# First pass of a graph network kernel: the gathered groups' one-hots made on ScalarE instead of VectorE

## The chip, the cores and the metric

The kernel runs on one core of one Trainium2 chip. The metric is the device time of one execution in microseconds (us). The core has five engines with a queue of instructions each: PE (TensorE, matrix products), DVE (VectorE), ACT (ScalarE), POOL (GpSimd) and SP (SyncE, which here only issues transfers). They run side by side and wait for one another on semaphores; an engine works through its own queue in order.

## The reference, cut to what matters

A layer norm and two graph layers over 12500 nodes of 128 features and 400000 edges, sorted by destination. The first pass, which the change touches, is the sum of `h[src]` over the edges of each destination, and the number of edges of each:

```python
def _sage_conv(h, src, dst, W_l, W_r, b, num_nodes):
    msg = h[src]
    agg = jax.ops.segment_sum(msg, dst, num_segments=num_nodes)
    deg = jax.ops.segment_sum(jnp.ones_like(dst, dtype=h.dtype), dst, num_segments=num_nodes)
    agg = agg / jnp.maximum(deg, 1.0)[:, None]
    return agg @ W_l + h @ W_r + b
...
h = jnp.maximum(_layernorm(x, axis=-1), 0.0)
out = relu(_sage_conv(h, src, dst, W1_l, W1_r, b1, 12500))
out = _sage_conv(out, src, dst, W2_l, W2_r, b2, 12500)
x = x + out + h
# then a second norm and a message layer over the same edges, and out is x plus it
```

## The kernel before, in words

The program runs stages one after the other: set-up, norm, **first pass** (`first_pass`, L854), first hop, second pass, second hop, message pass, output. Each ends in a barrier. The change lies in the first pass alone, which stands at about 232 to 2610 us of the span.

The first pass sums `h` over the edges in two ways that run interleaved.

- **Dense part.** The edges of the nodes with most edges are cut into tiles of 128 edges and 41 blocks (`PARTS`, L37: 3 blocks of part 1, 5 of part 2, 9 of part 3, 24 of part 4). A block has a *count phase* and an *apply phase*. In the count phase DVE makes two one-hots in fp16 per tile (`row_hot`, L986, and `key_hot`, L987, in a ring of KR = 4 tiles), PE multiplies them (L1049) into one of two PSUM buffers `build`, two to five tiles to a *unit*, and ACT evicts each unit to `counts` (L1108). Unit `gi` on PE waits for the eviction of unit `gi - 2` (L1041). In part 4 a block has 12 units of 2 tiles. When the last unit is evicted, ACT issues the store of `counts` to HBM (`count_tab`, 3.2 MB, L1119), and PE runs the apply phase: 100 products of `counts` with the table of `h` in SBUF (L1064). ACT copies the sums (L1126), PE merges them (L1079), DVE adds them into `agg`.
- **Sparse part.** The other edges form 318 *groups* of 640 edges (T = 5 tiles). For each group SP loads its indices (`idx`, L895), POOL gathers the rows of `h` by five indirect transfers (L712, called in `gather`, L919), DVE makes the group's one-hot `hot` in fp32 (`mark`, L939: one instruction, L706, that subtracts the window's base from the destinations and compares with `iota_w`, 128 x 320 elements), ACT copies it to fp16 (`halve`, L1094), PE counts with the fp16 one-hot (`count_tiles`, L722) and sums the rows with the fp32 one (`sum_tiles`, L717), DVE takes count and sums out of PSUM bank 6 (`keep`, L949). The rows, indices and one-hots have three buffers (R3); the load of `idx` for group `p` waits until group `p - 3` is summed (L893), and the gather waits for `idx`.

`shares` (L845) sets the order on every engine by hand: groups are dealt out between the units of the count phase (`before` of them; in part 4 three, behind units 3, 7 and 11) and between the ten parts of the apply phase (`after`; in part 4 three). 12 groups are left for the end. On DVE, `sparse` (L943) marks the next group and then keeps the one before. On ACT, `more` (L1112) halves the next group behind the same unit's eviction; behind the last unit that stands ahead of the store's issue.

## Time and profile before

| what | us |
|---|---|
| median of 3 runs (8995.82 to 8999.34) | 8997.44 |
| profiled execution's own time | 9003.28 |
| its span | 9001.3 |
| first pass, from its first work to the end of the last block | 232 to 2536.9 |

The span is the stretch from the first to the last instruction in the trace; the rest of the execution's time lies around it. Busy time of an engine does not count its waits. "Idle before" in a row is the time in which the engine stood still just ahead of such an instruction, and the releaser is what ended it. A matrix product appears twice, as weight load (PEld) and as matmul (PE); the granted clock (PEclk) is a share of TensorE's full 2.4 GHz. An indirect transfer's row on POOL is the time in which POOL prepares it, not that of the transfer.

### The profile page before, as it was taken

How to read it: one execution, taken by the hardware profiler on the slowest of the kernel's cores; microseconds unless marked ns; L12 is line 12 of the kernel's file. 1: busy time of each engine (PE TensorE's matmuls, PEld its weight loads, DVE VectorE, ACT ScalarE, POOL GpSimd, SP SyncE). 2: the span in 40 equal slices, each digit the busy share in tenths (PEclk: the TensorE clock that was granted, in tenths of full speed). 3: DMA queues.
4: the chain of work that ended last, by engine and by line, in shares of the span. 5: the costliest groups of instructions: out<-in, count | busy, mean ns of one | idle time of the engine just before them, and what ended most of it. 6: DMA issues, size and time to landing. Idle time of an engine off the chain costs nothing. (4 is left out here: it accounts for less than half of the span.)

```text
span 9001.3 us, 156131 instructions
## 1 busy us (share of the span) xinstructions
PE 7822.6 (87%) x44932; PEld 5771.7 (64%) x44932; DVE 4514.7 (50%) x12940; ACT 2120.4 (24%) x3391; POOL 6402.7 (71%) x6520
## 2 busy tenths in 40 slices
PE   3899889898967777777776999999999999999999
PEld 2444445555555455555545788888888888888888
DVE  7666454444422222222224566665666556666663
ACT  3222222333323222222222111111111112111112
POOL 3777777777756777777773677777777777777773
PEclk8899999999978888888886788988888889888888
DMA  4222333333335555555543222222222222222222
GB/s 159 77 88 86 108 91 120 118 117 117 116 97 163 133 135 134 135 134 134 135 121 96 65 58 58 58 58 58 58 58 58 58 58 58 58 58 58 58 58 86
DMA packets 655564, 830.52 MB, mean 92 GB/s; under 512 B 403024, under 2 KB 453921, under 8 KB 649425
## 3 DMA queue, kind: packets, MB, share of 16 engines
q0 software_dynamic: 202080, 414.26, 17.5%
q10 hardware_dynamic: 151834, 300.84, 10.5%
q1 hardware_dynamic: 301526, 114.06, 5.1%
q8 instruction: 43, 0.70, 0.0%
q14 instruction: 81, 0.66, 0.0%
HBM read 620.97 MB, written 207.61 MB: 92 GB/s over the span
## 5 line engine op out<-in xcount | busy, mean ns | idle before, releaser
L712 POOL DMA_INDIRECT arena<-up_tab,edge_i x3125 | 2948.8, 944 | 977.8 <-issue 932.5
L712 POOL DMA_INDIRECT rows<-h_tab,idx x1590 | 1741.8, 1095 | 634.0 <-issue 460.5
L712 POOL DMA_INDIRECT rows<-o_tab,idx x1590 | 1520.7, 956 | 489.8 <-issue 470.2
L1572 PEld LDWEIGHTS psum<-onehot,arena 128*128 128x128 f32 x12500 | 1646.6, 209 | 290.6 <-issue 100.2
L1572 PE MATMUL psum<-onehot,arena 128*128 128x64 f32 x12500 | 1612.7, 289 | 47.0 <-DVE arena L1618 46.7
L717 PE MATMUL psum<-hot,rows 128*128 128x64 f32 x6380 | 982.8, 310 | 727.4 <-DMA rows<-o_tab,idx 314.4
L717 PEld LDWEIGHTS psum<-hot,rows 128*128 128x128 f32 x6380 | 913.7, 223 | 840.4 <-issue 826.9
L1562 PE MATMUL psum<-M,work 128*128 128x256 f32 (+1 forms) x3750 | 1037.0, 422 | 0.0
L1562 PEld LDWEIGHTS psum<-M,work 128*128 128x128 f32 x3750 | 791.9, 226 | 298.1 <-issue 189.9
L1352 PE MATMUL psum<-arena 128*128 128x384 bf16 x4100 | 933.4, 387 | 7.9 <-DMA arena<-count_tab 7.9
L1049 PE MATMUL psum<-key_hot,row_hot 128*128 128x500 f16 (+2 forms) x3070 | 734.5, 359 | 107.6 <-DVE key_hot L987 75.4
L1597 ACT ACTIVATE work<-psum,MB 128x384 f32<-128x384 f32 x625 | 363.2, 581 | 1793.5 <-PE psum L1543 1788.6
L1064 PE MATMUL psum<-arena 128*128 128x385 bf16 x4100 | 757.7, 345 | 0.0
L1643 DVE TENSOR_TENSOR arena<-arena,psum 128x480 f32<-128x480 f32 x625 | 407.1, 651 | 660.3 <-DMA arena<-up_tab,edge_i 659.8
L1352 PEld LDWEIGHTS psum<-arena 128*128 128x128 f16 x4100 | 476.0, 119 | 337.1 <-issue 182.0
L1601 ACT ACTIVATE work<-psum,MB 128x384 f32<-128x384 f32 x625 | 363.2, 581 | 1387.2 <-PE psum L1550 1387.2
L987 DVE TENSOR_SCALAR key_hot<-iota_k,keys 128x1000 f16<-128x1000 f16 (+2 forms) x1535 | 689.8, 449 | 0.0
L1108 ACT ACTIVATE arena<-psum 128x1000 f16<-128x1000 f32 (+2 forms) x539 | 497.8, 942 | 647.6 <-PE psum L1049 645.2
L1543 PE MATMUL psum<-embT,M 40*128 40x128 f32 x3750 | 639.8, 309 | 11.8 <-DMA embT<-emb_tab 11.8
L730 DVE TENSOR_TENSOR arena<-arena,psum 128x64 f32 (+1 forms) x720 | 162.3, 225 | 913.4 <-PE psum L717 501.0
L1550 PE MATMUL psum<-work,M 128*128 128x384 f32 x1250 | 608.1, 573 | 0.7 <-ACT work L1597 0.7
L1064 PEld LDWEIGHTS psum<-arena 128*128 128x128 f16 x4100 | 407.1, 102 | 304.9 <-issue 60.8
(227 smaller groups left out, 8069.3 us busy)
## 6 DMA issues: line engine op xcount, KB each, us to landing
count_tab<-arena ACTq DMA_DIRECT2D x41, 3200.0 KB
arena<-count_tab ACTq DMA_DIRECT2D x410, 320.0 KB
arena<-up_tab,edge_i POOLq DMA_INDIRECT x3125
rows<-h_tab,idx POOLq DMA_INDIRECT x1590
rows<-o_tab,idx POOLq DMA_INDIRECT x1590
root_tab<-slot_c SPq DMA_DIRECT2D x50, 256.0 KB, 2.2
arena<-root_tab SPq DMA_DIRECT2D x50, 256.0 KB, 2.9
emb_tab<-turned ACTq DMA_DIRECT2D x125, 100.0 KB
```

What stands on the lines that cost most here:

```text
L712: pool.indirect_dma_start(out=to[:, D * t:D * (t + 1)], out_offset=None, in_=tab, in_offset=bass.IndirectOffsetOnAxis(ap=nodes[:, t:t + 1] ...
L717: last = nc.tensor.matmul(to[:, 0:W], rows[:, D * t:D * (t + 1)], hot[:, t, :], start=(t == 0), stop=(t == T - 1))
L987: nc.vector.tensor_scalar(key_hot[:, k % KR, 0:H * part.width], iota_k[:, 0:H * part.width], keys[:, 0, k:k + 1], None, ALU.is_equal).then ...
L1049: last = nc.tensor.matmul(to[:, i, 0:half], row_hot[:, k % KR, :], key_hot[:, k % KR, half * i:half * (i + 1)], start=(t == 0), stop=(t == ...
L1064: last = nc.tensor.matmul(bank[4][:, 0:HP - 1], counts[:, h, :], parts[:, h, 0:HP - 1], start=(h == 0), stop=(h == H - 1))
L1108: nc.scalar.activation(counts[:, :, part.width * gi:part.width * (gi + 1)].rearrange("p (a h) j -> p a h j", a=2), build[gi % 2][:, :, 0:h ...
L1352: last = nc.tensor.matmul(bank[2 + side][:, 0:3 * D], counts[:, h, :], parts[:, h, 0:3 * D], start=(h == 0), stop=(h == H - 1))
L1543: last = nc.tensor.matmul(psum_1[:, P * j:P * (j + 1)], M0[:, j, :], embT[:, q % S, :], start=True, stop=True)
L1550: nc.tensor.matmul(psum_2, M1[:, :], hidden1, start=True, stop=True).then_inc(pre2, 1)
L1562: last = nc.tensor.matmul(to[:, 2 * D * j:2 * D * j + n], hidden2[:, P * j:P * (j + 1)], M2[:, 0:n], start=False, stop=(j != 0))
L1572: last = nc.tensor.matmul(sums[:, W * half:W * (half + 1)], msgs[:, q % S, MP * t + D * half:MP * t + D * (half + 1)], onehot[:, q % S, t, ...
L1643: nc.vector.tensor_tensor(m[:, :, 2:8:2, :], v_row, y, ALU.mult).then_inc(product_made, 1)
```

## The change

For a sparse group DVE's one instruction and ACT's copy are replaced by eight instructions on ACT: `place` (one activation of 128 x 5: base minus destination), `distances` (five activations of 128 x 64, one for each tile: the absolute value of `iota_w` plus that place), and `ones_of` twice (128 x 320: the positive part of one minus the distance, once to fp16 and once to fp32). Distances of whole numbers are whole, so the result is the same one-hot. Between the three steps ACT waits for its own results (`placed_at`, `far_made`). PE waits for `onehot_made`, which now comes from the last of the eight; `halved` is still counted, and nothing waits for it. DVE's `mark` is gone, and `sparse` on DVE is `keep` alone. ACT now waits for the group's indices itself.

```diff
+        def place(to, nodes, base):
+            return nc.scalar.activation(to, nodes, ACT.Identity, bias=base, scale=-1.0)
+        def distances(to, places):
+            for t in range(T):
+                last = nc.scalar.activation(to[:, t, :], iota_w[:, :], ACT.Abs, bias=places[:, t:t + 1])
+            return last
+        def ones_of(to, distance):
+            return nc.scalar.activation(to, distance, ACT.Relu, bias=unit[:, :], scale=-1.0)
...
-                        def mark(p, j, r):
-                            dve.wait_ge(idx_in[j % R3], r * 16 + 16)
-                            onehot_of(hot[:, j % R3], idx[:, j % R3, 1], sparse_base[:, ds(p, 1)]).then_inc(onehot_made, 1)
                         def sparse(p, j, r):
-                            if not (isinstance(p, int) and p == SG - 1):
-                                mark(p + 1, j + 1, r + (j % R3 == R3 - 1))
                             if begun(p):
                                 keep(p - 1, (j - 1) % R3)
...
-                            pe.wait_ge(halved, p + 1)
+                            pe.wait_ge(onehot_made, p + 1)
...
-                        def halve(p, j):
+                        def mark(p, j, r):
                             if isinstance(p, int) and p == SG:
                                 return
-                            act.wait_ge(onehot_made, p + 1)
-                            nc.scalar.activation(hot_half[:, j % R3], hot[:, j % R3], ACT.Copy).then_inc(halved, 1)
+                            act.wait_ge(idx_in[j % R3], r * 16 + 16)
+                            place(places[:, :], idx[:, j % R3, 1], sparse_base[:, ds(p, 1)]).then_inc(placed_at, 1)
+                            act.wait_ge(placed_at, p + 1)
+                            distances(far, places).then_inc(far_made, 1)
+                            act.wait_ge(far_made, p + 1)
+                            ones_of(hot_half[:, j % R3], far[:, :, :]).then_inc(halved, 1)
+                            ones_of(hot[:, j % R3], far[:, :, :]).then_inc(onehot_made, 1)
...
                             def more(j):
-                                halve(p + (j + 1), j + 1)
+                                mark(p + (j + 1), j + 1, r + (j + 1) // R3)
```

ACT's queue before, at the end of the count phase in part 4's loop: evictions (L1108), the copies of a one-hot (L1098), the store of `counts`:

```order
L1104 REGISTER_ALU
L1108 ACTIVATE arena<-psum 128x100x10
L1104 REGISTER_ALU
L1108 ACTIVATE arena<-psum 128x100x10
L1097 REGISTER_ALU
L1098 ACTIVATE hot_half<-hot 128x320
L1118 ISA
L1119 ISA
L1119 DMA count_tab<-arena 128x12800
```

The same place now (the eviction is L1122, the store L1133, `place` L713, `distances` L718, `ones_of` L723):

```order
L1118 REGISTER_ALU
L1122 ACTIVATE arena<-psum 128x100x10
L1106 ISA
L713 ISA
L713 ACTIVATE places<-idx,sparse_base 128x5
L1108 REGISTER_ALU
L718 ACTIVATE far<-iota_w,places 128x64 x5
L723 ACTIVATE hot_half<-far,unit 128x320
L723 ACTIVATE hot<-far,unit 128x320
L1132 ISA
L1133 ISA
L1133 DMA count_tab<-arena 128x12800
```

Eight activations stand where one stood, between two evictions as well as between the last eviction and the store.

DVE's queue before, behind a unit in part 4's loop: a tile's one-hots (L986, L987), then the mark (L706) and the first row of the keep (L955):

```order
L986 TENSOR_SCALAR row_hot<-iota_k,keys 128x128
L987 TENSOR_SCALAR key_hot<-iota_k,keys 128x1000
L706 ISA
L706 SCALAR_TENSOR_TENSOR hot<-idx,sparse_base,iota_w 128x320
L954 REGISTER_ALU
L955 COPY seen<-psum 64x1
```

The same place now (a tile's one-hots are L996 and L997, the keep begins at L965):

```order
L991 REGISTER_ALU
L996 TENSOR_SCALAR row_hot<-iota_k,keys 128x128
L997 TENSOR_SCALAR key_hot<-iota_k,keys 128x1000
L960 REGISTER_ALU
L965 COPY seen<-psum 64x1
```

The two rows of L706 are gone from DVE, and the keep follows the tile at once.

## Rows read from the trace of the kernel before

**Rows 1.** The page, part 1: busy us, share of the span, instructions

```profile
PE 7822.6 (87%) x44932; PEld 5771.7 (64%) x44932; DVE 4514.7 (50%) x12940; ACT 2120.4 (24%) x3391; POOL 6402.7 (71%) x6520
```

**Rows 2.** Busy time by stretch: part 2, part 4, two blocks, one store

```profile
core 0: us, PE busy (x) PEld busy (x) DVE busy (x) ACT busy (x) POOL busy (x), PEclk, DMA share, GB/s
518.80:876.70 357.90, 327.13 (x1896) 172.68 (x1895) 222.74 (x883) 87.79 (x130) 260.72 (x225) 0.95 0.30 89
...
1443.70:2536.90 1093.20, 982.99 (x6025) 574.57 (x6022) 526.84 (x1964) 350.45 (x456) 771.42 (x720) 0.96 0.37 116
...
1992.80:2035.10 42.30, 39.36 (x252) 23.19 (x251) 21.80 (x82) 14.60 (x19) 28.68 (x26) 1.00 0.37 119
2035.10:2084.90 49.80, 43.23 (x252) 25.45 (x251) 22.39 (x82) 14.61 (x19) 35.92 (x35) 0.90 0.36 113
...
2055.50:2066.00 10.50, 7.09 (x46) 4.06 (x46) 0.84 (x4) 0.47 (x1) 6.68 (x8) 0.98 0.97 357
```

**Rows 3.** Instruction groups by form, 232 to 2537 us: busy, mean ns, idle before

```profile
L712 POOL DMA_INDIRECT rows<-h_tab,idx x1535 | 1688.9, 1100 | 617.3 <-issue 444.9 <-DMA idx<-in_edge_cols 172.3
...
L717 PE MATMUL psum<-hot,rows 128*128 128x64 f32 x3060 | 428.3, 290 | 140.9 <-DMA rows<-h_tab,idx 140.6
```

**Rows 4.** The same for part 4 alone, 1443.7 to 2536.9 us

```profile
L712 POOL DMA_INDIRECT rows<-h_tab,idx x720 | 772.0, 1072 | 321.9 <-issue 205.6 <-DMA idx<-in_edge_cols 116.4
...
L717 PE MATMUL psum<-hot,rows 128*128 128x64 f32 x1440 | 195.8, 284 | 39.4 <-DMA rows<-h_tab,idx 39.3
...
L706 DVE SCALAR_TENSOR_TENSOR hot<-idx,sparse_base,iota_w 128x320 f32<-128x320 int32 x144 | 78.2, 543 | 227.4 <-DMA idx<-in_edge_cols 227.4
L1098 ACT ACTIVATE hot_half<-hot 128x320 f16<-128x320 f32 x144 | 67.0, 465 | 326.7 <-DVE hot L706 320.6 <-issue 6.1
```

**Rows 5.** ACT in order of time, a count phase of part 4: start, length

```profile
2047.34 1.91 ACT L1108 ACTIVATE arena<-psum 128x1000 f16<-128x1000 f32 x2 [0.39 <-PE psum L1049]
2049.13 0.46 ACT L1098 ACTIVATE hot_half<-hot 128x320 f16<-128x320 f32 x1
...
2055.18 0.34 ACTq L1119 DMA_DIRECT2D count_tab<-arena  x1
```

**Rows 6.** PE in order of time, the same block

```profile
2048.12 0.32 PE L722 MATMUL psum<-one_half,hot_half 128*64 128x1 f16 x5
2048.37 1.33 PE L717 MATMUL psum<-hot,rows 128*128 128x64 f32 x10
...
2052.08 1.90 PE L1049 MATMUL psum<-key_hot,row_hot 128*128 128x500 f16 x8 [0.44 <-ACT arena L1108]
2053.91 0.32 PE L722 MATMUL psum<-one_half,hot_half 128*64 128x1 f16 x5
...
2066.28 2.37 PE L717 MATMUL psum<-hot,rows 128*128 128x64 f32 x10 [3.69 <-DMA rows<-h_tab,idx]
```

**Rows 7.** ACT in order of time in the norm stage: activations with per-partition operands

```profile
129.19 0.30 ACT L488 ACTIVATE rstd<-mean_var,eps 128x4 f32<-128x4 f32 x1
129.74 1.65 ACT L645 ACTIVATE arena<-arena,shift,rstd 128x128 f32<-128x128 f32 x4 [0.24 <-DVE shift L613]
131.56 0.63 ACT L548 ACTIVATE arena<-arena 128x512 f32 x1 [0.17 <-ACT arena L645]
```

**Rows 8.** All groups of ACT by form, for one activation's mean ns

```profile
L645 ACT ACTIVATE arena<-arena,shift,rstd 128x128 f32<-128x128 f32 x100 | 41.1, 482 | 10.3 <-DVE shift L613 10.2
```

**Rows 9.** POOL in order of time, a count phase of part 2

```profile
677.81 5.17 POOL L712 DMA_INDIRECT rows<-h_tab,idx  x1 [0.30 <-issue]
683.28 0.94 POOL L712 DMA_INDIRECT rows<-h_tab,idx  x1 [0.30 <-issue]
```

**Rows 10.** DVE in order of time, the same stretch

```profile
682.44 0.41 DVE L987 TENSOR_SCALAR key_hot<-iota_k,keys 128x800 f16<-128x800 f16 x1
682.78 0.54 DVE L706 SCALAR_TENSOR_TENSOR hot<-idx,sparse_base,iota_w 128x320 f32<-128x320 int32 x1
683.24 0.14 DVE L955 COPY seen<-psum 64x1 f32<-64x1 f32 x1
```

More of the change, by code:

```diff
@@ L152, in program @@
         zeros = sb("zeros", [P, 1])
-        eps = sb("eps", [P, 1])
+        eps, unit = sb("eps", [P, 1]), sb("unit", [P, 1])
         bn6, mean_var = sb("bn6", [P, S, NK, 6]), sb("mean_var", [P, S, NK, 2])
@@ L277, in _ @@
                     pool.memset(eps[:, :], LN_EPS)
+                    pool.memset(unit[:, :], 1.0)
                     pool.memset(ones_rows[:, :], 1.0)
@@ L871, in first_pass @@
                 hot_half = tile("hot_half", [P, R3, T, W], F16)
+                far, places = tile("far1", [P, T, W]), tile("places1", [P, T])
                 inner = ExitStack()
@@ L875, in first_pass @@
                 idx_in, rows_in = [sig.one(f"idx_in{q}") for q in range(R3)], [sig.one(f"rows_in{q}") for q in range(R3)]
-                halved = sig.one("halved")
+                halved, placed_at, far_made = sig.some("halved", "placed_at", "far_made")
                 set_up, onehot_made, summed, seen_copied, added, hots_made, listed = sig.some(
@@ L998, in more @@
                                 sparse(p + j, j, r + j // R3)
-                            if not begun(b):
-                                mark(0, 0, 0)
                             shares(part.groups, part.before, make, more)
@@ L1112, in more @@
                             def more(j):
-                                halve(p + (j + 1), j + 1)
+                                mark(p + (j + 1), j + 1, r + (j + 1) // R3)
                             if not begun(b):
-                                halve(0, 0)
+                                mark(0, 0, 0)
                             shares(part.groups, part.before, evict, more)
@@ L1129, in _ @@
                         for p in range(IN_BLOCKS, SG):
-                            halve(p + 1, p + 1)
+                            mark(p + 1, p + 1, (p + 1) // R3)
                         act.wait_ge(stored, 16 * DB)
```

## The prediction, as it was put on record before the result was known

> **What bounds the kernel now.** I read the page's part 1 first: PE is busy 87% of the span, DVE 50%, ACT 24% and POOL 71% [rows 1]. That would make a move from DVE to ACT look harmless on both ends, but these are means over stages, and the change lives in one. So the second view is busy time by stretch, cut at the ends of the merging products that close the four parts [rows 2]. In part 2 PE is busy for 327.1 of 357.9 us, in part 4 for 983.0 of 1093.2 us. POOL is as close to its end as PE: the 720 gathers of part 4 are busy for 772 us, and between two of them POOL stands still for about 0.3 us that nothing in the profile releases (205.6 us over them all) [rows 4]. 772 + 206 + 116 (waits for indices) is the whole part. So two chains run side by side, PE's products and POOL's gathers, and whichever falls behind sets the pace.
>
> The third view is two blocks of part 4. One takes 42.3 us at a granted clock of 1.00, the next 49.8 us at 0.90 with the same 252 products [rows 2]. In the longer one PE waits 3.69 us for gathered rows [rows 6], and the ten summing products behind the wait take 2.37 us instead of the 1.33 us that they take earlier in that block. The wait stands where the store of `counts` has the DMA engines at a busy share of 0.97 [rows 2]: gathers that POOL prepares while the store runs land only when it is done. A gather prepared before the store does not hurt. Over part 4 the sum of this is 1093.2 - 24 x 42.3 = 78 us, half of it waits for rows (39.3 us [rows 4]), the rest products at half clock (the 1.2 GHz level) behind them and other small waits. Parts 1 to 3 hold another 140.6 - 39.3 = 101 us of waits for rows [rows 3, 4].
>
> The fourth view is the order of time in a count phase. Between two groups of part 4 PE spends 2053.91 - 2048.12 = 5.79 us [rows 6], of which 0.44 us is a wait for ACT's eviction. ACT has idle time there, but evicts strictly in step: two evictions take 1.91 us, and the copy 0.46 us stands right behind the fourth [rows 5].
>
> **The change, part by part.** *ACT's new work.* An activation of 4 elements with a per-partition operand takes 0.30 us, one of 128 elements with two of them 0.482 us, and four such in a row 1.65 us, so the next begins (1.65 - 0.48) / 3 = 0.39 us after the one before, 0.09 us ahead of its end [rows 7, 8]. The step from 4 to 128 elements with one operand more is 0.18 us; the copy of 320 elements without such an operand takes 0.465 us [rows 4]. From these I estimate 0.29 us for `place`, 0.34 us for one distance (0.25 us from start to start) and 0.55 us for one of the two `ones_of` (0.46 us from start to start). A wait of ACT for its own result cost 0.17 us of idle time [rows 7]; there are two. One mark: 0.29 + 0.17 + 4 x 0.25 + 0.34 + 0.17 + 2 x 0.46 = 2.9 us, I take 2.83 with waits at 0.14. Bounds: 2.7 us if the distances follow each other more closely, 3.8 us if the registers and the index wait of each step add 0.3 us. It replaces 0.37 us of ACT's queue. Over 318 groups that is 780 us more on ACT, most of it beside PE's apply phases, where ACT has nothing else to do.
>
> *Where it is not hidden.* In part 4 two of a block's three marks stand between evictions. Take the end of unit 3 on PE as zero. ACT ends eviction 3 at 1.1 us; the mark goes from 1.0 to 3.83; eviction 4 ends at 4.83. PE does the group (1.65 us with its listing product about 1.85) and units 4 and 5 (some 1.9 us [rows 6]) by 3.7 us, and then must wait for eviction 4 before unit 6. Units 6 and 7 follow at 4.85 to 6.78. The distance between groups becomes 6.78 us instead of 5.79: 0.99 us for each of 2 x 24 marks, **+48 us**. Bounds: 41 us at a mark of 2.7, 94 us at 3.8. The third mark stands behind the last eviction and delays no product. In parts 1 and 2 a unit takes PE longer (4 or 5 tiles) and has a shorter eviction, so the same sum leaves slack; in part 3 the slack is about zero, at most 0.2 us for each of 36 marks, 7 us, which I keep for the range.
>
> *What leaves DVE.* 318 instructions of 0.543 us (0.46 us from start to start, [rows 10]). In the count phases of parts 1 and 2 DVE works without a gap and sets PE's pace there; 3 x 8 + 5 x 5 = 49 marks stand in them: 49 x 0.46 = 22 us if nothing else is late. What is late next is POOL, whose busy time with its 0.3 us gaps fills these parts (260.7 + 225 x 0.3 = 328 of 357.9 us in part 2 [rows 2]). I take half, **-11 us**, and 0 and -22 as ends. DVE also no longer waits for indices (227.4 us in part 4 [rows 4]), which was beside PE's apply phases and gains nothing by itself.
>
> *The store moves.* It stands behind the last mark in ACT's queue and is issued while the last instruction of that mark runs [rows 5], so it comes 2.83 - 0.46 = 2.4 us later behind the last eviction. In part 4 the count phase is also 2.0 us longer. POOL gets 4.4 us more to prepare the first apply group's rows ahead of the store. In the block of [rows 6] the store was issued at 2055.18 us and POOL finished the five gathers of that group some 2 us into it; of the 24 blocks those that suffer missed by no more than about 5 us. DVE, now waiting for PE and ACT in part 4, also leaves POOL more room. I expect most of the 78 us of part 4 to go and keep 12: **-66 us**, with 0 and -78 as ends. In parts 1 to 3 a later store cuts both ways: a group that now gets through before it saves its wait, one that is still caught waits 2.4 us longer, as PE arrives when it did. 17 blocks x 2.4 = +41 us at worst; half of the 101 us of waits, -50, at best; I take **0**.
>
> Sum: 48 - 11 - 66 + 0 = -29, with the rounding -30 us. The profiled execution took 9003.3 us, 5.8 us more than the median of the runs, so it would become 8973, and the median 8997.4 becomes **8967 us**.
>
> **A rule that speaks against the change.** The gather prepared at 677.81 us took 5.17 us, not 0.94, while DVE made one fp16 one-hot after the other; it ended 0.2 us into DVE's mark, and the next took 0.94 us within mark and keep [rows 9, 10]. The mark is therefore a time in which POOL gets on, and it goes away. The Trainium skill, page "SBUF — State Buffer", section "Who interferes with whom", says the same in general: a VectorE instruction in a two-port mode locks GpSimd out for its whole length, while one with two SBUF inputs stands only against GpSimd's reads. By that rule a shorter opening is a loss to POOL; the trace agrees in the row of 5.17 us.
>
> **The rivals.** *ACT becomes the bound and the gathers stay late.* The point is a mark above 3.4 us, or gathers in part 4 that stay as late as they are. For it: ACT's chain has two waits for itself and eight starts. Against it: the count phase's own growth gives POOL the time. At 3.4 us the 48 marks cost 75 us; with a third of part 4's 78 us gone and the 11 us on DVE the sum is +38: 9035 us. *POOL loses its opening.* In parts 1 and 2 (60 gathers in each of 3 blocks, 45 in each of 5) DVE streams one-hots without the mark's 0.46 us. If half of the 49 marks had let one more gather through, each would now wait for the next keep, some 5 us, of which perhaps a third reaches PE: 25 x 5 / 3 = +41, less 18 us in part 4: 9020 us. *The store catches the same gathers later.* In all 17 blocks of parts 1 to 3 +41, against -18 in part 4 and -11 on DVE: +12, 9009 us, no change to speak of. *The idle PE drops its clock.* Part 4's new waits are some 1.1 us each, and the 0.44 us of now left the clock full [rows 6]; behind 3.69 us it had fallen. A drop behind a third of 48 waits at about 1.5 us each would be +24 on the forecast: 8991.
>
> **How the numbers follow.** What this kernel's measurement can tell from no change is about 0.2%, 18 us. The forecast, with an own range of 8925 to 8979, gets 0.50; ACT as bound 0.14; POOL's opening 0.10; the same gathers caught 0.18; the clock 0.08. Faster by more than 0.2% is the forecast and a little of the last: 0.52. No change is the third rival, the clock, and parts of the others: 0.25. Slower: 0.23. The low end adds -78 instead of -66, -22 instead of -11 and some of the -50: 8925. The high end is just above the first rival: 9040.
>
> **What would show it.** In the changed profile a mark on ACT of 2.7 to 3.1 us from `place` to the second `ones_of`; 6.6 to 7.0 us between the groups of part 4's count phases, with PE's wait put down to ACT's eviction; blocks of part 4 all near 44.3 us, part 4 at about 1075 us; waits for gathered rows in part 4 under 10 us; parts 1 and 2 some 11 us shorter together. The forecast is wrong if the wait behind a mark is over 1.6 us, if blocks of part 4 still differ by 5 us or more, or if gathers in parts 1 and 2 take longer on POOL in the mean than now.

## The result, and the profile after

The changed kernel takes **8895.3 us** (median of 4 runs, 8887.7 to 8911.8) against 8996.6 us (4 runs): ratio 0.989, interval 0.9877 to 0.9903, 101 us less. The forecast was 8967 us, a gain of 30; its range ended at 8925. The profiled execution went from 9003.3 to 8894.8 us.

The page's part 1 of the changed kernel, to hold against [rows 1]:

```profile
PE 7731.8 (87%) x44932; PEld 5726.1 (64%) x44932; DVE 4378.1 (49%) x12622; ACT 2774.9 (31%) x5617; POOL 6235.1 (70%) x6521
```

ACT has 655 us more, DVE 137 less, as a move between them must show. The unexpected figure is POOL's: 168 us less busy time with the same gathers. Busy time by stretch says where: first parts 1 and 3 of the kernel before (parts 2 and 4 are in [rows 2]), then the four parts of the changed kernel.

```profile
core 0: us, PE busy (x) PEld busy (x) DVE busy (x) ACT busy (x) POOL busy (x), PEclk, DMA share, GB/s
233.28:518.79 285.51, 248.53 (x1525) 140.72 (x1526) 192.86 (x821) 58.12 (x102) 221.46 (x187) 0.91 0.27 80
...
876.72:1443.70 566.98, 486.43 (x2908) 281.40 (x2907) 294.79 (x1087) 146.13 (x198) 434.36 (x404) 0.93 0.33 100
```

```profile
233.13:505.22 272.09, 243.85 (x1525) 138.47 (x1526) 176.75 (x785) 135.84 (x362) 204.44 (x188) 0.93 0.29 84
505.22:826.73 321.51, 308.12 (x1896) 168.00 (x1895) 205.39 (x838) 180.53 (x445) 223.52 (x222) 0.99 0.32 98
826.73:1372.27 545.54, 478.07 (x2908) 285.29 (x2907) 261.17 (x1006) 310.70 (x765) 401.20 (x409) 0.92 0.34 105
1372.27:2438.26 1065.99, 955.10 (x6025) 563.07 (x6022) 471.66 (x1820) 650.07 (x1471) 698.05 (x721) 0.98 0.37 119
```

Parts 1 to 4 became 13, 36, 21 and 27 us shorter. Part 4 was forecast at -18 us; parts 1 to 3, forecast at -11 together, gave -71. There POOL is busy for 829 us instead of 917, and PE for 1030 instead of 1062; the granted clock rose in parts 1 and 2 (0.91 to 0.93, 0.95 to 0.99) and not in part 3 (0.93 and 0.92).

The groups by form over the blocks (first two rows) and in part 4 alone (third), to hold against [rows 3, 4]:

```profile
L727 POOL DMA_INDIRECT rows<-h_tab,idx x1537 | 1527.1, 994 | 678.5 <-issue 453.2 <-DMA idx<-in_edge_cols 225.3
...
L732 PE MATMUL psum<-hot,rows 128*128 128x64 f32 x3060 | 421.5, 287 | 65.9 <-DMA rows<-h_tab,idx 65.9
...
L732 PE MATMUL psum<-hot,rows 128*128 128x64 f32 x1440 | 191.3, 280 | 0.0
```

A gather takes 0.99 us on POOL instead of 1.10. PE's waits for rows fell from 140.6 to 65.9 us, in part 4 from 39.3 to nothing. In what follows a *long gather* is one of 2.5 us or more on POOL: the kernel before has 43 in its first pass, the changed one 2.

### The profile page after: what moved, and what is told of

Same layout as the page of the kernel before. It is cut to its first block and busy times, and to the rows that moved or that the text cites. A ratio compares the mean times of both kernels' runs of the same rounds, so it can differ in the third digit from the quotient of the medians.

```text
span 8893.0 us, 158293 instructions
## 1 busy us (share of the span) xinstructions
PE 7731.8 (87%) x44932; PEld 5726.1 (64%) x44932; DVE 4378.1 (49%) x12622; ACT 2774.9 (31%) x5617; POOL 6235.1 (70%) x6521
## 5 line engine op out<-in xcount | busy, mean ns | idle before, releaser
L727 POOL DMA_INDIRECT rows<-h_tab,idx x1590 | 1577.1, 992 | 694.7 <-issue 467.0
L732 PE MATMUL psum<-hot,rows 128*128 128x64 f32 x6380 | 962.3, 305 | 664.8 <-DMA rows<-o_tab,idx 342.5
L732 PEld LDWEIGHTS psum<-hot,rows 128*128 128x128 f32 x6380 | 888.3, 218 | 777.2 <-issue 764.9
L1072 PE MATMUL psum<-arena 128*128 128x385 bf16 x4100 | 727.5, 335 | 0.0
L997 DVE TENSOR_SCALAR key_hot<-iota_k,keys 128x1000 f16<-128x1000 f16 (+2 forms) x1535 | 704.0, 459 | 0.0
L1366 PEld LDWEIGHTS psum<-arena 128*128 128x128 f16 x4100 | 471.8, 118 | 332.2 <-issue 172.0
L1122 ACT ACTIVATE arena<-psum 128x1000 f16<-128x1000 f32 (+2 forms) x539 | 491.5, 936 | 392.6 <-PE psum L1057 392.0
L1057 PEld LDWEIGHTS psum<-key_hot,row_hot 128*128 128x128 f16 x3070 | 247.5, 98 | 557.3 <-issue 429.1
```

Of the source, the lines that this page charges most:

```text
L727: pool.indirect_dma_start(out=to[:, D * t:D * (t + 1)], out_offset=None, in_=tab, in_offset=bass.IndirectOffsetOnAxis(ap=nodes[:, t:t + 1] ...
L732: last = nc.tensor.matmul(to[:, 0:W], rows[:, D * t:D * (t + 1)], hot[:, t, :], start=(t == 0), stop=(t == T - 1))
L997: nc.vector.tensor_scalar(key_hot[:, k % KR, 0:H * part.width], iota_k[:, 0:H * part.width], keys[:, 0, k:k + 1], None, ALU.is_equal).then ...
L1057: last = nc.tensor.matmul(to[:, i, 0:half], row_hot[:, k % KR, :], key_hot[:, k % KR, half * i:half * (i + 1)], start=(t == 0), stop=(t == ...
L1072: last = nc.tensor.matmul(bank[4][:, 0:HP - 1], counts[:, h, :], parts[:, h, 0:HP - 1], start=(h == 0), stop=(h == H - 1))
L1122: nc.scalar.activation(counts[:, :, part.width * gi:part.width * (gi + 1)].rearrange("p (a h) j -> p a h j", a=2), build[gi % 2][:, :, 0:h ...
```

## The experiments

Two theories. **D**: what pays is that DVE's mark is gone, which makes POOL's gathers shorter. **S**: what pays is that the store of `counts` comes later. One view sums all runs: parts 1 to 3 together and part 4 by the profiled execution (cut at the ends of the merging products), and the long gathers. Each ratio is against runs of the kernel before made beside it (their medians were 8992 to 9005 us), so rows made at different times are best compared by ratio. The profiled execution is one of the runs behind the median, and in three rows it lies well off it: 30 us above for "mark on DVE too", 21 us above for "count phases only", 32 us below for "split, dummy of two operands".

| kernel | median us | ratio to before, interval | parts 1-3 | part 4 | long |
|---|---|---|---|---|---|
| before | 8992 to 9005 | 1 | 1210 | 1093 | 43 |
| changed | 8895.3 | 0.989, 0.9877-0.9903 | 1139 | 1066 | 2 |
| changed, store earlier | 8915.4 | 0.9914, 0.9896-0.9931 | 1151 | 1068 | 2 |
| before, store later | 9003.9 | 1.0012, 1.0002-1.0021 | 1208 | 1101 | 41 |
| before, no mark | 8924.8 | 0.9926, 0.9905-0.9947 | 1145 | 1076 | 0 |
| changed, mark on DVE too | 8939.2 | 0.993, 0.9914-0.9947 | 1191 | 1071 | 31 |
| changed, dummy of two operands | 8967.7 | 0.9969, 0.9958-0.9979 | 1215 | 1066 | 32 |
| changed, dummy of one operand | 8934.5 | 0.9931, 0.9908-0.9954 | 1186 | 1066 | 6 |
| before, split store | 8896.0 | 0.9891, 0.9869-0.9913 | 1168 | 1028 | 27 |
| changed, split store | 8864.0 | 0.986, 0.9835-0.9884 | 1106 | 1066 | 2 |
| the same, a fifth of the gathers left out | 8768.9 | 0.9746, 0.9729-0.9762 | 1026 | 1064 | 2 |
| split, dummy of two operands | 8948.2 | 0.9948, 0.9931-0.9964 | 1158 | 1063 | 32 |
| split, dummy of one | 8916.3 | 0.9903, 0.9886-0.9919 | 1151 | 1067 | 6 |
| split, dummy of one, as long as the mark | 8936.2 | 0.9936, 0.9915-0.9956 | 1176 | 1065 | 34 |
| split, dummy of two, count phases only | 8930.9 | 0.9925, 0.99-0.995 | 1178 | 1066 | 40 |
| split, dummy of two, apply phases only | 8872.6 | 0.9862, 0.9838-0.9885 | 1119 | 1066 | 0 |
| split, ScalarE's mark in parts 1-3 only | 8832.7 | 0.9811, 0.9795-0.9827 | 1113 | 1024 | 7 |

### The store's time against the mark's leaving DVE

The changed kernel with the store issued ahead of the last mark of a count phase:

```diff
-shares(part.groups, part.before, evict, more)
+shares(part.groups, part.before, evict, lambda j: None if j == part.before - 1 else more(j))
...
-for j in range(part.before, part.before + part.after):
+for j in range(part.before - 1, part.before + part.after):
```

> The changed kernel with one thing moved: ACT issues the store of counts right behind the last eviction, ahead of the count phase's last mark, as the kernel before did. Theory S (the gain of parts 1 to 3 comes from the later store, which lets gathered rows through before it): the gathers of the first apply group are caught again, about +6 us in each of 5 blocks of part 2 and +1 to +3 us in the rest, so some 30 to 60 us back: 8925 to 8955 us, waits for rows in part 2 again near 18 us. Theory D (it comes from VectorE, which no longer holds up POOL or PE): within 12 us of the changed kernel's 8895, gathers on POOL still at 0.97 to 1.1 us in the mean.

The kernel before with six activations ahead of the store:

```diff
+for i in range(6):
+    nc.scalar.activation(filler[:, i], spread(iota_w...), ACT.Copy)
```

> The kernel before with six activations of 128 x 320 that write nothing anybody reads on ACT between the last eviction's wait and the store, about 2.3 us, so that the store is issued as late as in the changed kernel; VectorE still makes the one-hots. Theory S: parts 1 to 3 gain what the changed kernel gained there, some 40 to 70 us, and part 4 up to 40: 8900 to 8955 us. Theory D: gathers stay as slow on POOL (1.10 us in the mean) and are caught as before, only 2.4 us later: within 15 us of 8997 or up to 40 us slower.

The kernel before without DVE's mark (one static one-hot, ACT's copy stays and waits for the indices):

```diff
-dve.wait_ge(idx_in[j % R3], r * 16 + 16)
-onehot_of(hot[:, j % R3], idx[:, j % R3, 1], ...).then_inc(onehot_made, 1)
...
+act.wait_ge(idx_in[j % R3], r * 16 + 16)
```

> The kernel before without VectorE's mark: the fp32 one-hots are made once ahead of the loop and stay (so sums and counts are those of fixed one-hots), ACT still copies them to fp16 for each group, behind its index wait; the store is as early as before. Theory D: VectorE's part alone brings the gain and part 4 pays nothing on ACT: parts 1 to 3 some 60 to 75 us shorter, part 4 30 to 75 us, so 8850 to 8910 us, gathers at 1.0 us in the mean. Theory S: only the 11 us that the prediction gave to VectorE: 8980 to 8995 us.

The changed kernel with DVE's mark put back beside ACT's, whose fp32 one-hot goes to a spare tile:

```diff
+onehot_of(hot[:, j % R3], idx[:, j % R3, 1], ...).then_inc(onehot_made, 1)
...
-ones_of(hot[:, j % R3], far[:, :, :]).then_inc(onehot_made, 1)
+ones_of(hot_spare[:, :, :], far[:, :, :]).then_inc(halved, 1)
```

> The changed kernel with VectorE's mark put back beside it: VectorE makes the fp32 one-hot as before, ACT still runs all eight activations (its fp32 one goes to a tile that nobody reads), the store as late as in the changed kernel. Theory S: the gain of parts 1 to 3 stays and part 4 pays 48 us on ACT: 8900 to 8930 us. Theory D: parts 1 to 3 as slow as before or slower; part 4 gains by its longer count phase alone: 8970 to 9040 us, gathers near 1.1 us in the mean in parts 1 and 2.

The later store alone gains nothing (+0.12%), and taken from the changed kernel it costs 20 us, 12 of them in parts 1 to 3; 8915 us lies between the ranges of the two theories. Without the mark parts 1 to 3 fall by 66 us and the long gathers are gone; with it put back 52 us and 31 long gathers return (44 us by the median of the whole). Theory D carries parts 1 to 3; the store's time is worth something only where gathers are quick. Both times of theory D missed their ranges all the same: without the mark part 4 fell by 17 us and not by 30 to 75, so the whole came to 8925 us instead of 8850 to 8910; with the mark put back parts 1 to 3 stayed 19 us below the kernel before, and the whole came to 8939 instead of 8970 to 9040.

### Why a mark on DVE costs POOL

The changed kernel with a dummy on DVE in the mark's place, on static data, result unused; once the mark's own operation (two operands from SBUF), once a minimum (one operand):

```diff
+onehot_of(busy[:, j % R3], busy_in[:, :], iota_p[:, 0:1])
```

> The changed kernel, with a dummy instruction on DVE where the mark stood: the same subtract-and-compare over 128x320 elements with the same two operands from SBUF, but on static data, so that it waits for no index list, and into a tile that nobody reads. Three theories of why POOL's row gathers got faster. Theory P (the mark's two operands from SBUF stood in POOL's way): long gathers come back (2.5 us or more: over 20, where the kernel before had 43, the changed kernel 2 and the kernel with DVE's mark put back 31), POOL's mean gather is about 1.05 us, and the time is 8925 to 8950, near the 8939 of the kernel with the mark put back. Theory W (the mark's wait for the index list held DVE and what is behind it): long gathers stay under 5, the time within 8890 to 8910. Theory T (0.54 us of DVE's time for each group, whatever runs in it): the time as under theory P, and the next kernel, with another instruction of like length, shows the same.

```diff
+nc.vector.tensor_reduce(busy_least[:, j % R3, :], spread(iota_w...), axis=AX.X, op=ALU.min)
```

> The changed kernel, with a dummy instruction on DVE where the mark stood: a minimum over 128x320 elements, one operand from SBUF, into a tile that nobody reads, about as long as the mark or a little shorter (DVE's time for a group within 0.2 us of the kernel before). Theory P (two operands from SBUF): few long gathers (under 5), POOL's mean gather at or under 1.01 us, the time within 8890 to 8912. Theory T (DVE's time alone): long gathers over 20 and 8925 to 8950, as the kernel with the two-operand dummy. Theory W (the wait for the index list): under 5 long gathers in both.

The wait for indices is out: neither dummy has it, and both cost. Two operands gave 32 long gathers and one gave 6, which looked like the second operand. But the one-operand dummy cost 39 us all the same, and it was shorter, 0.472 us against 0.54. So it was run again at the mark's length, with the split store of the next section. DVE's rows of that dummy, of the short one and of the two-operand one, up to 2380 us:

> The changed kernel with the split store and the dummy of one operand from SBUF on DVE, over 128x384 elements instead of 320, so that it is as long as the mark was (about 0.54 us; the shorter one took 0.47 us and cost 52 us in the median). If its length on DVE is what makes gathers long: over 20 long gathers and the time of the two-operand dummy, 8935 to 8960. If the second operand from SBUF is: under 10 long gathers, POOL's mean gather in part 3 at or under 1.01 us, the time 8910 to 8935.

```diff
-spread(iota_w..., [P, T, W])
+spread(iota_w..., [P, T + 1, W])
```

```profile
L961 DVE TENSOR_REDUCE busy_least<-iota_w 128x6 f32<-128x384 f32 x294 | 158.4, 539 | 0.0
```

```profile
L961 DVE TENSOR_REDUCE busy_least<-iota_w 128x5 f32<-128x320 f32 x298 | 140.5, 472 | 0.0
```

```profile
L707 DVE SCALAR_TENSOR_TENSOR busy<-busy_in,iota_p,iota_w 128x320 f32<-128x320 int32 x296 | 158.8, 537 | 0.0
```

At 0.539 us one operand gives 34 long gathers and 8936 us, as two give 32 and 8948. The second operand is not needed: 0.067 us more of DVE's time per group turned 6 long gathers into 34. The phases, with the two-operand dummy on the split store (for the apply phases alone the condition is `not counting`):

```diff
-if not (isinstance(p, int) and p == SG - 1):
+if not (isinstance(p, int) and p == SG - 1) and counting:
```

> The changed kernel with the split store and the dummy of two operands from SBUF on DVE, only in the count phases. In all phases it cost 84 us in the median (8948 against 8864) and 49 in parts 1 to 3 of the profiled execution (1158 against 1106). Theory N (the count phases, where DVE streams tiles without a gap, are where its time and POOL's openings are scarce): nearly all of the loss stays, parts 1 to 3 at 1145 to 1160, long gathers (2.5 us or more) over 20. Theory A (the gathers are hurt wherever the dummy runs): less than two thirds of the loss, parts 1 to 3 under 1140.

> The same with the dummy only in the apply phases and behind the blocks. Theory N: within 10 us of the kernel without a dummy, parts 1 to 3 at 1100 to 1116, long gathers under 8. Theory A: parts 1 to 3 at 1120 to 1140, gathers in part 3 at 1.02 us or more.

In the count phases alone it costs 72 us of parts 1 to 3, in the apply phases alone 12. In both it cost 52 (the expectation has 49), less than the sum, but two of these profiled executions lie off their medians. By the medians, against 8864 us, the three cost 67, 9 and 84 us. What a long gather looks like: POOL and DVE in order of time, a count phase of part 3, kernel before.

```profile
1029.45 3.58 POOL L712 DMA_INDIRECT rows<-h_tab,idx  x1 [0.30 <-issue]
1029.47 0.24 DVE L986 TENSOR_SCALAR row_hot<-iota_k,keys 128x128 f16<-128x128 f16 x1
1029.63 0.47 DVE L987 TENSOR_SCALAR key_hot<-iota_k,keys 128x1000 f16<-128x1000 f16 x1
...
1031.68 0.53 DVE L706 SCALAR_TENSOR_TENSOR hot<-idx,sparse_base,iota_w 128x320 f32<-128x320 int32 x1
1032.14 0.14 DVE L955 COPY seen<-psum 64x1 f32<-64x1 f32 x1
...
1033.34 0.94 POOL L712 DMA_INDIRECT rows<-h_tab,idx  x1 [0.30 <-issue]
```

The same in a count phase of part 3 of the changed kernel:

```profile
1014.93 0.94 POOL L727 DMA_INDIRECT rows<-h_tab,idx  x1 [0.30 <-issue]
1015.32 0.25 DVE L996 TENSOR_SCALAR row_hot<-iota_k,keys 128x128 f16<-128x128 f16 x1
1015.48 0.64 DVE L997 TENSOR_SCALAR key_hot<-iota_k,keys 128x1000 f16<-128x1000 f16 x1
1016.04 0.23 DVE L996 TENSOR_SCALAR row_hot<-iota_k,keys 128x128 f16<-128x128 f16 x1
1016.18 0.94 POOL L727 DMA_INDIRECT rows<-h_tab,idx  x1 [0.30 <-issue]
```

In the first, four tiles (a `row_hot` and a `key_hot` each) stand back to back at 0.55 us each and the gather ends in what follows them. In the second, the gather ends beside a `key_hot` of 0.64 us instead of 0.47: here DVE is the one held. Over the 43 long gathers of before DVE was idle for 1.8% of their length, and every one of them ended beside a mark or the one-hots of a keep. What lets a gather through between two one-hots in one kernel and not in the other is not settled; that 0.067 us tips it suggests an order of arrival, which no run here isolates. The Trainium skill, page "SBUF — State Buffer", section "Who interferes with whom", says of a VectorE instruction in a two-port mode that whoever issues first holds the ports it shares with GpSimd for the whole instruction, and that issue order and not the shape of the operation decides who blocks. Both stretches are compatible with that, with a gather of 3.58 us in one and a `key_hot` of 0.64 us in the other; no run here shows which instruction held the ports.

### The store in pieces

`counts` goes out as 128 rows of 25.6 KB; during the store the trace shows 16 such packets in each microsecond and next to no others. Laid out with its ten pieces outermost, the same bytes go in packets of 2560 bytes:

```diff
-count_tab = table("count_tab", [DB, P, H // PH, PH * BW], F16)
+count_tab = table("count_tab", [DB, H // PH, P, PH * BW], F16)
```

> The changed kernel with the table of counts laid out with its 10 pieces outermost, so that the store of a block's counts goes in pieces of 2560 bytes and not of 25.6 KB for each partition; the same bytes, the same place in the program. Theory S (the store holds all 16 DMA engines in long pieces, and the gathers and index loads that are issued in it land behind it): gathers land during the store, the waits of the apply phases for rows in parts 1 to 3 (56 us in the changed kernel) shrink to under 25, and the time is 8840 to 8875. Rival B (the store takes the same bandwidth in any pieces, and smaller pieces cost it time): the store takes longer than 9 us, the waits stay at 45 to 60 us, the time is 8885 to 8910. Rival R (the pass that reads the table again pays for the other layout): the first pass gains as under theory S, and the rest of the program is over 10 us longer.

> The kernel before with the same other layout of the table of counts, its store in pieces of 2560 bytes. Theory S with theory P (the gathers of the kernel before are held by DVE's mark, the store being a second cause that shows only where gathers are quick): a small gain, 8975 to 8993. If the store is the whole of it, the gain is that of the changed kernel with the same layout, 25 to 55 us: 8940 to 8970. If the pieces don't matter: 8990 to 9000.

The kernel before gains 97 us by this, as much as by the whole change, where 0 to 18 were expected; the changed kernel gains 31. PE in order of time at the first apply group, behind a store issued at 1979.74 us, to hold against the last of [rows 6]:

```profile
1984.91 1.98 PE L1064 MATMUL psum<-arena 128*128 128x385 bf16 x11
1986.82 0.32 PE L722 MATMUL psum<-one_half,hot_half 128*64 128x1 f16 x5
1987.07 1.33 PE L717 MATMUL psum<-hot,rows 128*128 128x64 f32 x10
```

The store still runs (busy share of the DMA engines 1.06 from 1986 to 1988; a packet counts whole where it starts), but the rows are there and the wait of 3.69 us is gone. The Trainium skill, page "DMA: Bandwidth & Descriptors", section "Queues, rings and completion order", says that a DMA engine takes its queues in turn and drains a whole packet before it switches. The trace agrees: packets of 0.1 us instead of 1.0 us let the others land. The stages behind the first pass, where the table is read back, took 10 and 2 us more; that is within the 18 us by which they differ among the profiled executions of all these kernels.

The four kernels of mark and store make a square. Parts 1 to 3: 1210 (before), 1139 (change), 1168 (split), 1106 (both); the change gives -71 or -62 and the split -42 or -33, nearly additive. Part 4:

```profile
1402.75:2430.50 1027.75, 955.25 (x6024) 560.40 (x6022) 539.17 (x1964) 351.21 (x456) 735.05 (x723) 0.99 0.39 124
```

```profile
1340.05:2406.31 1066.26, 957.54 (x6024) 562.93 (x6022) 464.90 (x1820) 650.40 (x1471) 699.95 (x721) 0.98 0.38 119
```

The first is before with the split store: 1093.2 - 1027.8 = 65 us of starvation gone. The second is the changed kernel with it: 38.5 us longer, the price of ACT's marks alone. With the long-piece store the change pays 38 and cures 65: 1093 + 38 - 65 is the 1066 that it has.

### What bounds parts 1 to 3

POOL's row for part 3, in order: before, changed, changed with split store, changed with the short one-operand dummy.

```profile
L712 POOL DMA_INDIRECT rows<-h_tab,idx x404 | 434.6, 1076 | 132.8 <-issue 118.2 <-DMA idx<-in_edge_cols 14.6
```

```profile
L727 POOL DMA_INDIRECT rows<-h_tab,idx x409 | 401.6, 982 | 144.4 <-issue 118.9 <-DMA idx<-in_edge_cols 25.5
```

```profile
L727 POOL DMA_INDIRECT rows<-h_tab,idx x408 | 397.2, 973 | 126.4 <-issue 116.1 <-DMA idx<-in_edge_cols 10.3
```

```profile
L727 POOL DMA_INDIRECT rows<-h_tab,idx x407 | 404.2, 993 | 172.6 <-issue 116.1 <-DMA idx<-in_edge_cols 56.6
```

The "issue" share is 0.3 us for each gather and falls on every one, so POOL's cost of a gather is its length plus 0.3. In part 3 of the kernel before that is 553 of 567 us: POOL is full, though its busy share reads 77%. Shorter gathers then pass to the time as far as POOL stays full: -33 us of busy time, +11 of waits for indices, -21 for the part. Over all kernels the same holds. Of the changes of 50 us or more in POOL's busy time over parts 1 to 3, against the changed kernel with the same store, each came back as 0.8 to 1.05 us of these parts per us: before (also with the later store), the mark put back, the two-operand dummy (both stores and count phases alone), before with the split store, and the long one-operand dummy. The short dummy stands out, with 21 to 22 us more of gathers and 44 to 47 us more of time.

A direct test leaves out one gather of five, and its transfer with it:

```diff
-for t in range(T):
+for t in range(n):          # n = T - 1 in the first pass
```

> The changed kernel with the store in pieces of 2560 bytes, and of each group's five row gathers in the first pass only four (the fifth tile holds zeros, so that a fifth of the sparse edges is left out of the sums). Theory C (in parts 1 and 3 POOL's gathers are the bound: in part 3 45 of them in a block, each 0.97 us and 0.30 us to the next, are 57.2 us of the block's 58.2): with 36 gathers part 3's blocks fall to PE's own work, about 54 to 55 us (523 us to 485 to 500), part 1 falls from 266 to 245 to 256, parts 2 and 4 stay within 5 us of 316 and 1066, and the whole is 8810 to 8835 against 8864. Rival B (PE or its clock is the bound in all parts, and the waits for rows only the store): parts 1 and 3 fall by less than 8 us together, the whole is 8850 to 8864.

```profile
794.84:1259.98 465.14, 445.53 (x2908) 268.26 (x2907) 261.26 (x1006) 308.86 (x765) 312.32 (x324) 1.00 0.37 111
```

Part 1 falls by 21 us, part 3 by 58 (23 to 38 were expected), parts 2 and 4 by 1 and 2. The whole came to 8769 us instead of 8810 to 8835; the groups behind the blocks gained another 12 us. PE's share of part 3's 58 is 28 us: without waits the clock is granted at 1.00 (2.4 GHz throughout), with them at 0.94, a mean over 2.4 GHz and stretches at 1.2 GHz. So with the waits went 28 us beyond their own length. The two other dummies on the split store:

> The changed kernel with the store in pieces of 2560 bytes and the dummy of two operands from SBUF on DVE in the mark's place. Theory C with theory P: POOL's mean gather rises to 1.05 to 1.10 us in part 3, and its length passes to the blocks: 405 gathers by 0.1 us are 40 us there, part 1 some 7 us, part 2 0 to 15; the whole is 8900 to 8925. If the dummy cost in the kernel with the long-piece store came by the collision with the store alone, the whole is 8864 to 8880.

> The changed kernel with the store in pieces of 2560 bytes and the dummy of one operand from SBUF on DVE. With the store in long pieces it cost 39 us though the gathers stayed short: DVE's tiles came later (26.6 us against 14.5 in part 3), and POOL stood 56.6 us for index lists there against 25.5. Theory C: with POOL the bound at 0.98 + 0.30 us for a gather and the store out of its way, DVE's time is hidden: the waits for index lists in part 3 stay under 15 us, part 3 is under 535 (523 without the dummy), the whole 8864 to 8885. Theory T (DVE's time is a cost of its own): 8890 to 8910.

The first has longer gathers in part 3 (405 x 0.08 us, measured +32 for the part). Its span in the profiled execution, 8914 us, lies where it was expected; the median of its runs, 8948 (8916 to 8967), lies above. The second was expected to be hidden and was not: 52 us by the medians (39 by the ratios) with gathers at 0.995 us in part 3, and +32 there as well, of which 405 x 0.02 us are gathers. Its way shows with the long-piece store, a block of part 3 (count phase, apply phase), with the dummy and without:

```profile
1038.44:1069.77 31.33, 27.48 (x154) 14.18 (x154) 27.26 (x103) 22.43 (x49) 20.57 (x21) 0.89 0.19 43
1069.77:1103.47 33.70, 27.42 (x171) 17.83 (x170) 4.53 (x19) 12.19 (x37) 23.75 (x26) 0.85 0.44 149
```

```profile
1012.81:1040.34 27.53, 25.21 (x154) 13.35 (x152) 24.28 (x91) 21.77 (x47) 19.83 (x21) 1.00 0.22 51
1040.34:1071.87 31.53, 26.77 (x172) 17.77 (x172) 5.25 (x22) 12.73 (x40) 22.99 (x25) 0.89 0.46 156
```

DVE needs 27.3 us of the count phase instead of 24.3, PE waits for its tiles, the clock goes from 1.00 to 0.89, the sums and with them the next index loads come later, and POOL stands (56.6 us of waits in part 3 against 25.5). So a dummy's time on DVE costs in two ways: longer gathers, and tiles that come late. How much of the second is in the change itself can be read from PE's counting products, here of part 3 before, changed, and with the short dummy:

```profile
L1049 PE MATMUL psum<-key_hot,row_hot 128*128 128x500 f16 x649 | 164.8, 379 | 17.4 <-DVE key_hot L987 14.0
```

```profile
L1057 PE MATMUL psum<-key_hot,row_hot 128*128 128x500 f16 x649 | 156.8, 377 | 19.5 <-DVE key_hot L997 14.5 <-ACT arena L1122 3.3
```

```profile
L1063 PE MATMUL psum<-key_hot,row_hot 128*128 128x500 f16 x649 | 177.8, 413 | 29.7 <-DVE key_hot L1003 26.6 <-ACT arena L1128 1.6
```

Between the first two the waits for tiles do not fall (25 and 27 us over parts 1 to 3), but products of the same length stand closer together: 440 to 425 us over parts 1 to 3. So up to 15 of the 71 us may be tiles that come sooner. PE's waits for rows fell by 35 us there.

### ScalarE's mark where it is free

DVE's mark kept in part 4 and behind it, ACT's in parts 1 to 3, split store:

```diff
+if part is PARTS[-1]:
+    halve(p + (j + 1), j + 1)
+else:
+    mark(p + (j + 1), j + 1, r + (j + 1) // R3)
```

> The store in pieces of 2560 bytes; in parts 1 to 3 the one-hots on ScalarE as in the changed kernel, in part 4 and behind it on DVE as in the kernel before. Parts 1 to 3 as in the changed kernel with the split store (266, 316, 524), part 4 as in the kernel before with it (1028, against 1066 with ScalarE's): if the terms of the parts add up, 8864 - 38 = 8826, within 8815 to 8840. If part 4's gain needs what the other parts leave it (gathers that run ahead), or DVE's mark in part 4 costs POOL what it does elsewhere: 8845 to 8865.

8832.7 us, 0.9811 of before and 62 us under the changed kernel: the terms of the parts add up (8864 - 38 = 8826). Part 4 takes 1024 us.

## Why the prediction was wrong

**ACT's new work: right.** PE and ACT in order of time, a count phase of part 4 of the changed kernel:

```profile
1957.05 0.32 PE L737 MATMUL psum<-one_half,hot_half 128*64 128x1 f16 x5
...
1958.06 0.29 ACT L713 ACTIVATE places<-idx,sparse_base 128x5 f32<-128x5 int32 x1
1958.38 1.30 ACT L718 ACTIVATE far<-iota_w,places 128x64 f32<-128x64 f32 x5
...
1959.72 0.56 ACT L723 ACTIVATE hot_half<-far,unit 128x320 f16<-128x320 f32 x1
1960.18 0.55 ACT L723 ACTIVATE hot<-far,unit 128x320 f32<-128x320 f32 x1
1960.64 1.88 ACT L1122 ACTIVATE arena<-psum 128x1000 f16<-128x1000 f32 x2
1961.87 1.89 PE L1057 MATMUL psum<-key_hot,row_hot 128*128 128x500 f16 x8 [1.29 <-DVE key_hot L997]
...
1963.69 0.32 PE L737 MATMUL psum<-one_half,hot_half 128*64 128x1 f16 x5
```

The mark takes 2.67 us (2.83 forecast, 2.7 the lower bound), the distance between groups is 6.64 us (6.78 forecast, 5.79 before). 48 x 0.85 = 41 us; the square of kernels gives 38.5; the term was +48. The wait of 1.29 us is put down to DVE's `key_hot`, not to ACT as I had said it would be, but it is ACT's. All tiles, units and evictions of the pass are in the trace, so they can be counted: the two tiles that PE needs here were finished at 1960.06 and 1960.60, the eviction that frees its buffer at 1961.63, and PE goes 0.24 us behind that, as it does in the median behind the evictions that it waits for. Counted in this way, PE's waits for evictions in part 4 went from 21.2 to 62.2 us, which is the 41.

**Starvation in part 4: right in the outcome, half of its reason not needed, the size by luck.** All 24 blocks take 43.9 to 45.2 us (44.3 forecast), and no wait for rows is left. I gave POOL 4.4 us more ahead of the store, 2.4 by the later store and 2.0 by the longer count phase. The later store alone left 45 us of part 4's waits for rows (39.3 before), the mark's leaving alone 27; the changed kernel with the store issued earlier has 1.5, and part 4 at 1068. With the long-piece store, the kernels with at most 3.1 us of these waits are those with ACT's longer count phase. The term was -66 and the square gives -65, but by two errors that cancel: without starvation a block takes 42.8 us in the mean and not 42.3, so 65 us were there and not 78, and all of them went, not all but 12. Part 4 came out at -27 instead of -18 by ACT's term alone (38.5 for 48).

**What leaves DVE: the step that failed.** I counted the 49 marks in the count phases of parts 1 and 2, 0.46 us each, halved it because "what is late next is POOL" (-11, ends 0 and -22), and gave part 3 nothing. The gathers' length was taken as given. It was not: with DVE's 0.54 us gone it fell from 1.19, 1.16 and 1.08 us to 1.09, 1.01 and 0.98 in parts 1 to 3, and POOL is the very engine that is full there. The experiments put 52 to 66 us of parts 1 to 3 on the mark's leaving, where the term was -11. Of that the way I had counted, DVE's tiles sooner at PE, is worth at most some 15 us; the rest goes with the gathers' length, 829 us of POOL's time instead of 917, for which I had no term. I had both halves on the page, POOL's rows filling the part [rows 2, 4] and a gather of 5.17 us under DVE's one-hots [rows 9], and did not put them together: the lower end should have held the excess of the long gathers.

**A rule that speaks against the change: the wrong sign.** The mark and the keep behind it are where a held gather got through [rows 9, 10], but taking it away did not cost an opening. It took 0.54 us per group out of DVE's queue, and the gathers got through between the one-hots. The rival built on it (9020) fell with it: the mean gather went down. I had also given the rule of the Trainium skill without its condition, told above, that the one that issues first holds the ports.

**The store moves: small, as said.** I took 0 in parts 1 to 3; the later store is worth 12 us there once gathers are quick, and 2 without. **The clock** as a rival (a drop behind part 4's new waits) did not come: part 4 has 0.98 instead of 0.96. It moved the other way in parts 1 and 2. There 24 of the 49 us are PE's own products, at a higher granted clock, as PE waits less, and some of them closer together. In part 3 the clock did not rise.

The rest of the program gave some 10 us in the profiled execution (108.5 in all, 98.5 of it in the four parts). 5 of them lie in the groups behind the blocks. The other 5 lie in later stages that the change does not touch, within the 18 us by which these differ among the profiled executions.

## What to carry to other kernels

Add an engine's fixed gap to the length of its instructions before calling it idle: a POOL that is busy 77% with 0.3 us between gathers was full, and a longer gather was longer time. When an instruction leaves an engine, ask which other engine's instruction lengths depend on it, not only whose waits. And look at the size of the pieces of a large transfer before moving work around it: another layout of one table gave as much as this change.

## What the runs showed of the hardware that was not expected

- Packets of 25.6 KB in one queue kept gathers and index loads of other queues from landing for the store's length (8.7 us in one block); with packets of 2560 bytes the store took half a microsecond longer (9.6 instead of 9.1 us in the median of 41) and they landed in its midst.
- A gather that takes 0.94 us on POOL while DVE is idle took 2.9 to 6.2 us beside back-to-back instructions on DVE, mostly fp16 one-hots; one more instruction per group on DVE made 6 such gathers at 0.472 us and 34 at 0.539 us, with one operand from SBUF as with two.
- Leaving out one gather of five took 81 x 1.27 = 103 us off POOL in part 3 and 58 us off the part, of which PE is then busy for 446 of 465 us. 28 of the 58 are PE's own products, at a granted clock of 1.00 instead of 0.94.
